# One slot order against another in a hand-ordered mLSTM and mixture-of-experts kernel: down projection ahead of all v batches, factors, route, top-2 and exponentials moved

## The chip, the cores and the metric

One core of a Trainium2 chip runs the whole program. The metric is the time of one execution on the device, in microseconds (us), as the median of several runs. The core has five engines with their own instruction streams: TensorE (PE in the rows, with PEld for its weight loads), VectorE (DVE), ScalarE (ACT), GpSimd (POOL) and SyncE (SP, which here only issues DMAs). Each stream runs in order; the streams meet in semaphores.

## The reference

Token ids of 8 sequences of 2048 tokens become embeddings, then one mLSTM mixer and one mixture-of-experts layer follow, each behind a layernorm and with a residual. All is float32.

```
h = pe[x]                                        # 8 x 2048 x 128
n = layernorm(h); x_m, x_og = split(n @ W_up.T)  # 256 + 256
x_m = silu(causal_conv4(x_m) + conv_b)
q, k, v = x_m @ Wq.T, x_m @ Wk.T, x_m @ Wv.T     # 8 heads of 32
i, f = log(sigmoid(gates of x_m) + 1e-6)
# chunkwise mLSTM: decay matrix from cumulated f and i, running state C, n, m
num = qbar @ C + ((q k^T) * D) @ v ; den = max(|qbar n + rowsum|, exp(-m)) + eps
y = (num / den + skip * x_m) * silu(x_og);  h = h + y @ W_down.T
n = layernorm(h); probs = softmax(n @ Wr.T + br); the two largest are kept
h = h + sum over the two experts of prob * (gelu(n @ W1[e] + b1[e]) @ W2[e] + b2[e])
```

## The kernel before

The program has three parts: tables of the up projection for each of the 1250 vocabulary rows (until about 50 us), the mixer with the routing (until about 1370 us), and the experts and the combination. The change touches only the mixer.

The mixer works in 32 **slots**, one for each `Step(chunk, group)`: 16 chunks of 128 positions, and two groups of 4 sequences (`G` = 4, called batches b = 0 to 3). All five engines walk the same 32 slots, written out one after another by `steps`. The order inside a slot is the order of the calls in each engine's own `slot(st)`; no scheduler is at work. A slot is pipelined over steps: in the slot of `st` the engines finish the attention of `st`, prepare the next step (`nx`: convolution, v, gates, decay factors), close the previous one (`pv`: gating of the output, down projection, residual), normalise and route `pp` (the one before `pv`), and place the tokens of `ppp`.

On TensorE a slot is: `turn_x(nx)` (L612, 8 transposes into the banks PJ[0] and PJ[1]; its second half, k = 1, waits for `top_steps`, which is `keep_logits` on VectorE, since PJ[1] also holds the logits); q and k projections of `st` (L628); transposes of the output, of the gate and of k for `pv` and `st` (L635, L644, L655); `project_vg(nx)` (L670: v and gates, into the two banks OX[0] and OX[1] in turn, so that batch 2 waits for `gates_biased` of batch 0, and batch 3 for that of batch 1); `project_down(pv)` (L679, which needs `y_ready`, the last step of `gate_output` on VectorE); scores of `st` (L695, in two halves of heads, the second pair of the first half waits for `h1_summed`); `rank(ppp)` (L773, L774); `turn_gates(nx)` (L706); four times `attend(st, b)` (L722, L736, L744, L722), with `turn_factors(nx)` (L714), `turn_xn(pp)` (L757, which waits for `cols_kept`, written by `keep_factors` on VectorE) and `route(pp)` (L765) between them.

On VectorE a slot is: `convolve(nx)` (L924 to L931), `gate_output(pv)` (y_s L938, y L943), `weigh_k(st)` (L957), `normalise_rows(pp)` (xn, L1066, which waits for the indirect stores of two steps earlier from the same buffer), `bias_gates(nx)` (L950) for two batches, `choose(ppp)` (L1091 to L1104), `add_residual(pv)` (L968), `bias_gates` for the other two, `weigh_scores(st)` (L986, eight heads in two halves), `gate_rows(nx)` (up to L1002, the row_stab from which the decay matrices are made), `decay_state` (L962), four times `sum_heads(st, b)` (L1019 inter, L1023 osum, L1032 state) with `keep_factors(nx)`, `place_tokens` and `probabilities` of `ppp`, `row_moments(pv)`, and `keep_logits(pp)` with `find_top(pp)` (L1078 to L1084) between them, and `normalise(st)` (den L1038 to L1044, h_tm L1047).

The decay matrices go a way of their own: SyncE stores row_stab of `nx` to memory and loads it back for all 128 partitions (L487, L490), GpSimd masks them (`mask`, two affine selects, L1583), and ScalarE takes their exponentials (`exp_weights`, L1422, two heads at a time: 0 to 1, called EARLY here, 2 to 3, 4 to 5, 6 to 7). GpSimd's slot is: `scale_rows(pp)` (L1589), eight indirect stores of the rows of `ppp.prev` (L1595), four gathers for the gate and four for x (L1558), and `mask(nx)`.

On ScalarE a slot is: `begin_conv(nx)` (L1379), `keep_q` and `keep_k` (L1385, L1390), a table load, `silu_x(nx)` (L1396), a table load, `keep_v` (L1403) for two batches, exponentials, `keep_v` for two batches, gates, exponentials, `exp_rows(nx)` (L1428 to L1431), `keep_xn(pp)` (L1436), and at the end EARLY of `nx`.

Of the kernel before, what the change touches and what calls it, by code (L numbers as in the profile page):

```python
# [27 lines left out]
ACT = mybir.ActivationFunctionType  # L28
# [33 lines left out]
def wait(engine, sem, per_step, step, i):  # L62

    if step.exists:
        engine.wait_ge(sem, per_step * step.n + i)
# [16 lines left out]
def build(nc, x, pe, w_up, w_q, w_k, w_v, w_ig, b_ig, w_fg, b_fg, conv_w, conv_b, skip, w_down, w_r, b_r, w1, b1, w2, b2, out):  # L82
# [8 lines left out]
    G = B // 2  # L91
    KT = INNER // P
# [33 lines left out]
    with ExitStack() as ctx:  # L126
# [10 lines left out]
        SC, PJ, OX = bank[0:4], bank[4:6], bank[6:8]  # L137
# [41 lines left out]
        with ExitStack() as mixer_ctx:  # L179
# [28 lines left out]
            kT = mix("kT", [P, KT, GT])  # L208
# [115 lines left out]
        qk_proj = sem("qk_proj")  # L324
        q_kept = sem("q_kept")
        k_kept = sem("k_kept")
# [127 lines left out]
        def is_last(st):  # L454
            return st is LAST
# [122 lines left out]
        def _(pe_):  # L578
# [137 lines left out]

            def attend(st, b):
                o, i, u = (OX[0], OX[1], PJ[0]) if b % 2 == 0 else (SC[0], SC[1], SC[2])
# [28 lines left out]
                if b == 0:  # L747
                    wait(pe_, sd_ready, NH, st, NH)
                own(1).then_inc(heads_out, 1)

# [25 lines left out]
            def slot(st):  # L776
# [11 lines left out]
                turn_k(st)  # L788
                if not is_last(st):
                    project_vg(nx, (0, 1))  # L790
                if pv.exists:
                    project_down(pv, False)
                if not is_last(st):
                    project_vg(nx, (2, 3))
                score(st, 0)
# [3 lines left out]
                if not is_last(st):  # L799
                    turn_gates(nx)  # L800
                attend(st, 0)
                if not is_last(st):
                    turn_factors(nx)
                attend(st, 1)
                if pp.exists:
                    turn_xn(pp, None if is_last(st) else nx)
                attend(st, 2)
                if pp.exists:
                    route(pp)
                attend(st, 3)  # L810

# [73 lines left out]
        def _(dve):  # L885
# [244 lines left out]
            def slot(st):  # L1130
# [5 lines left out]
                if pv.exists:  # L1136
                    gate_output(pv)
                weigh_k(st)
                if pp.exists:
                    normalise_rows(pp)  # L1140
# [17 lines left out]
                sum_heads(st, 0)  # L1158
                if not is_last(st):
                    keep_factors(nx)  # L1160
                if ppp.exists:
                    place_tokens(ppp)
                    probabilities(ppp)
                sum_heads(st, 1)
                if pv.exists:
                    row_moments(pv)
                sum_heads(st, 2)
                if pp.exists:
                    keep_logits(pp)
                    find_top(pp)  # L1170
                sum_heads(st, 3)
                normalise(st)
# [31 lines left out]
            gate_output(LAST)  # L1204
            add_residual(LAST)
            choose(LAST.prev.prev)
            place_rows(LAST.prev.prev)
# [154 lines left out]
        def _(act):  # L1362
# [23 lines left out]

            def keep_k(st):
                for m in range(KT):
                    wait(act, qk_proj, 2 * KT, st, KT + m + 1)
                    A.activation(kT[:, m, :], SC[2 + m][:, :], ACT.Copy).then_inc(k_kept, 1)  # L1390

# [51 lines left out]
            def slot(st):  # L1443
# [3 lines left out]
                if not is_last(st):  # L1447
                    begin_conv(nx)
                keep_q(st)
                keep_k(st)  # L1450
                if not is_last(st):
                    A.preload_act_table_set("silu_and_others")
                    silu_x(nx)
                    A.preload_act_table_set("natural_log_exp_and_others")
# [14 lines left out]
                if pp.exists:  # L1469
                    keep_xn(pp)  # L1470
                if not is_last(st):
                    exp_weights(nx, range(0, EARLY))

# [7 lines left out]
            exp_rows(first)  # L1481
            exp_weights(first, range(0, EARLY))
            steps(slot, act)
# [194 lines left out]
```

## Time and profile before

| | us |
|---|---|
| median of 3 runs | 1951.14 |
| lowest, highest of them | 1945.39, 1951.54 |
| the profiled execution | 1944.68 |
| its span in the trace | 1942.8 |

TensorE is busy for 1515.1 us of the span, VectorE for 1313.3, GpSimd for 939.9, ScalarE for 835.2. Times inside the trace are counted from the start of the span. In the rows a square bracket says how long the engine had been idle before the piece, and what ended the idle time. A matmul of float32 takes two instructions in the trace, so the counts of TensorE's pieces are twice those of the code.

### The profile page before, as it was taken

To read this page: it belongs to the slowest core of one execution; us is meant where nothing else is said; L and a number is where in the kernel's file an instruction comes from. 1 tells how busy PE (TensorE), PEld (TensorE's weight loads), DVE (VectorE), ACT (ScalarE), POOL (GpSimd) and SP (SyncE) were. 2 spreads that over 40 slices of the span, in tenths; PEclk is the share of its full clock that TensorE was granted. 3 is DMA by queue.
4 is the path that set the end of the run, shared out by engine and by line. 5 is a ranking of instruction groups with operands and counts; after the bars stand their busy time and mean duration, and the time that the engine had idled before them with its cause. 6 is when DMAs were issued, how large, how long until landed. Compare 5 with 4: busy or idle time off the path is not lost. (4 is left out here: it accounts for less than half of the span.)

```text
span 1942.8 us, 34207 instructions
## 1 busy us (share of the span) xinstructions
PE 1515.1 (78%) x10371; PEld 1207.1 (62%) x10371; DVE 1313.3 (68%) x4076; ACT 835.2 (43%) x2062; POOL 939.9 (48%) x945
## 2 busy tenths in 40 slices
PE   2498989889988989899888888888379998885000
PEld 1377767777777767777677776777357775663000
DVE  4277888888878888888888888887633334444222
ACT  1354455544555455544555445552035554442000
POOL 1322355445554555545655455554500007776776
PEclk8698999999999999999999999998579999998555
DMA  3523223232233323332233322332234345774333
GB/s 89 165 81 109 89 96 112 99 131 88 98 108 102 131 94 104 109 125 94 98 110 99 131 89 94 100 110 84 64 121 131 133 140 184 214 214 153 96 105 88
DMA packets 128077, 222.65 MB, mean 115 GB/s; under 512 B 20895, under 2 KB 84677, under 8 KB 123845
## 3 DMA queue, kind: packets, MB, share of 16 engines
q1 hardware_dynamic: 85509, 123.93, 18.4%
q0 software_dynamic: 30912, 76.07, 13.8%
q10 hardware_dynamic: 11520, 20.98, 2.8%
q8 instruction: 69, 1.13, 0.2%
q14 instruction: 67, 0.55, 0.1%
HBM read 160.29 MB, written 60.61 MB: 114 GB/s over the span
## 5 line engine op out<-in xcount | busy, mean ns | idle before, releaser
L1422 ACT ACTIVATE decay<-decay,cols 128x128 f32<-128x128 f32 x1024 | 311.5, 387 | 244.0 <-POOL decay L1583 244.0
L1638 POOL DMA_INDIRECT expert_rows<-slot_out,slot_idx x256 | 244.9, 956 | 279.1 <-issue 278.1
L1583 POOL TENSOR_SCALAR_AFFINE_SELECT decay<-decay 128x2048 f32<-128x2048 f32 x64 | 126.8, 2001 | 463.9 <-DMA decay<-stab_dram 463.9
L722 PE MATMUL bank<-v,decay 128*128 128x132 f32 x2048 | 304.1, 296 | 14.6 <-DVE decay L986 14.6
L1595 POOL DMA_INDIRECT slot_in<-xn,slot_i x256 | 266.5, 1041 | 99.5 <-issue 74.2
L722 PEld LDWEIGHTS bank<-v,decay 128*128 128x128 f32 x2048 | 275.2, 206 | 20.2 <-DVE decay L986 17.8
L986 DVE TENSOR_TENSOR decay<-bank,decay 128x512 f32<-128x512 f32 x256 | 164.5, 684 | 40.9 <-ACT decay L1422 22.4
L860 PE MATMUL bank<-tile_xT,w_now 128*128 128x512 f32 x320 | 163.1, 635 | 27.5 <-DVE tile_xT L1274 26.9
L670 PE MATMUL bank<-wvg,xm 128*128 128x272 f32 x512 | 135.0, 408 | 51.7 <-ACT xm L1396 41.2
L868 PE MATMUL bank<-w_now,hidden 128*128 128x128 f32 x1280 | 156.0, 275 | 0.0
L1558 POOL DMA_INDIRECT x_rows<-table_x,x_idx x132 | 126.1, 955 | 56.6 <-issue 55.0
L1558 POOL DMA_INDIRECT po_rows<-table_po,po_idx x128 | 125.1, 977 | 57.1 <-issue 55.6
L868 PEld LDWEIGHTS bank<-w_now,hidden 128*128 128x128 f32 x1280 | 149.5, 192 | 0.5 <-issue 0.5
L695 PE MATMUL bank<-qT,kT 32*128 32x128 f32 x2048 | 138.2, 295 | 14.0 <-DVE decay L986 11.9
L670 PEld LDWEIGHTS bank<-wvg,xm 128*128 128x128 f32 x512 | 94.3, 194 | 78.0 <-ACT xm L1396 48.7
L695 PEld LDWEIGHTS bank<-qT,kT 32*128 32x128 f32 x2048 | 118.6, 196 | 35.0 <-DVE decay L986 22.5
L628 PE MATMUL bank<-xm,wq 128*128 128x512 f32 x256 | 120.4, 614 | 21.0 <-DVE osum L1023 20.6
L1274 DVE COPY tile_xT<-bank 128x512 f32<-128x512 f32 x80 | 55.2, 690 | 115.7 <-PE bank L851 115.1
L1320 DVE SCALAR_TENSOR_TENSOR mixed<-expert_rows,probs_all,h_again 128x128 f32<-128x128 f32 x128 | 36.6, 347 | 143.0 <-DMA expert_rows<-slot_out,slot_idx 143.0
L931 DVE SCALAR_TENSOR_TENSOR conv<-bank,taps,conv 128x512 f32<-128x512 f32 x192 | 129.4, 744 | 1.1
L1032 DVE TENSOR_TENSOR state<-bank,state_d 32x66 f32<-32x66 f32 x512 | 112.9, 221 | 5.2
L628 PE MATMUL bank<-xm,wk 128*128 128x512 f32 x256 | 115.1, 592 | 0.0
(186 smaller groups left out, 2687.1 us busy)
## 6 DMA issues: line engine op xcount, KB each, us to landing
decay<-stab_dram SPq DMA_DIRECT2D x32, 2048.0 KB, 7.6
tile_rows<-slot_in SPq DMA_DIRECT2D x80, 256.0 KB, 2.7
slot_out<-tile_out ACTq DMA_DIRECT2D x80, 256.0 KB
h<-h_sb SPq DMA_DIRECT2D x32, 256.0 KB
h_again<-h SPq DMA_DIRECT2D x32, 256.0 KB
out<-out_rows SPq DMA_DIRECT2D x32, 256.0 KB, 2.8
slot_in<-xn,slot_i POOLq DMA_INDIRECT x256, 2.2
expert_rows<-slot_out,slot_idx POOLq DMA_INDIRECT x256
```

The costliest lines, as they stand in the source:

```text
L628: last = T.matmul(SC[at + m][:, :], w[:, k, m * P:(m + 1) * P], xm[st.g][:, k, :], start=k == 0, stop=k == KT - 1)
L670: last = T.matmul(OX[b % 2][:, 0:INNER + 2 * NH], xm[st.g][:, k, b * L:(b + 1) * L], wvg[:, k, :], start=k == 0, stop=k == KT - 1)
L695: one = T.matmul(SC[r][:, b * L:(b + 1) * L], kT[rows, k, b * L:(b + 1) * L], qT[rows, k, b * L:(b + 1) * L], start=True, stop=True)
L722: last = T.matmul(o[:, k * HPK * E1:(k + 1) * HPK * E1], decay[st.g][:, b * NH + k * HPK + r, 0:L], v1[st.g][:, b, k, r, :, :].rearrange(" ...
L860: T.matmul(bank[2 + 2 * t.g + k][:, :], w1_now[t.g][:, k * P:(k + 1) * P], tile_xT[t.g][:, :], start=True, stop=True).then_inc(hidden_out, 1)
L868: last = T.matmul(bank[6 + t.g][:, r * P:(r + 1) * P], hidden[t.g][:, k, r * P:(r + 1) * P], w2_now[t.g][:, k, :], start=k == 0, stop=k == ...
L931: V.scalar_tensor_tensor(at, PJ[k][:, :].rearrange("p (b t) -> p b t", b=G), taps[:, k, TAPS - 1 - by:TAPS - by], at, ALU.mult, ALU.add).t ...
L986: V.tensor_tensor(e, SC[r][:, :].rearrange("p (b t) -> p b t", b=G), e, ALU.mult).then_inc(sd_ready, 1)
L1422: last = A.activation(e, e, ACT.Exp, bias=cols[st.g][:, 0, b * NH + h:b * NH + h + 1])
L1558: Q.indirect_dma_start(out=rows[st.g][:, b, :], out_offset=None, in_=table[:, :], in_offset=bass.IndirectOffsetOnAxis(ap=idx[st.g][:, b:b ...
L1595: Q.indirect_dma_start(out=slot_in[:, :], out_offset=bass.IndirectOffsetOnAxis(ap=slot_i[st.g][:, j:j + 1], axis=0), in_=xn[st.g][:, j % G ...
L1638: Q.indirect_dma_start(out=expert_rows[st.g][:, j, :], out_offset=None, in_=slot_out[0:rows, :], in_offset=bass.IndirectOffsetOnAxis(ap=sl ...
```

## The change

Eight moves, and no instruction more or less:

- TensorE: `project_down(pv)` stands ahead of all four batches of `project_vg(nx)`, which go in one piece. `turn_factors(nx)` stands behind `attend(st, 1)` instead of `attend(st, 0)`. `route(pp)` stands inside `attend(st, 3)`, ahead of its last four matmuls.
- VectorE: `find_top` is taken one slot later, behind `weigh_k`, now for `ppp`. `keep_factors(nx)` stands behind `sum_heads(st, 1)`. `keep_logits(pp)` stands behind `sum_heads(st, 3)`. In the tail `find_top` of the third step from the end is added.
- ScalarE: EARLY of a step is taken in its own slot, behind `begin_conv`, instead of at the end of the slot before. The first table load stands between the two halves of `keep_k`.

```diff
-            def attend(st, b):
+            def attend(st, b, between=None):
...
+                if between is not None:
+                    between()
                 own(1).then_inc(heads_out, 1)
...
                 turn_k(st)
-                if not is_last(st):
-                    project_vg(nx, (0, 1))
                 if pv.exists:
                     project_down(pv, False)
                 if not is_last(st):
-                    project_vg(nx, (2, 3))
+                    project_vg(nx, range(G))
...
                 attend(st, 0)
+                attend(st, 1)
                 if not is_last(st):
                     turn_factors(nx)
-                attend(st, 1)
+                attend(st, 2)
                 if pp.exists:
                     turn_xn(pp, None if is_last(st) else nx)
-                attend(st, 2)
-                if pp.exists:
-                    route(pp)
-                attend(st, 3)
+                attend(st, 3, lambda: route(pp) if pp.exists else None)
...
                 weigh_k(st)
+                if ppp.exists:
+                    find_top(ppp)
...
                 sum_heads(st, 0)
-                if not is_last(st):
-                    keep_factors(nx)
...
                 sum_heads(st, 1)
+                if not is_last(st):
+                    keep_factors(nx)
...
                 sum_heads(st, 2)
+                sum_heads(st, 3)
                 if pp.exists:
                     keep_logits(pp)
-                    find_top(pp)
-                sum_heads(st, 3)
                 normalise(st)
...
             add_residual(LAST)
+            find_top(LAST.prev.prev)
...
-            def keep_k(st):
-                for m in range(KT):
-                    wait(act, qk_proj, 2 * KT, st, KT + m + 1)
-                    A.activation(kT[:, m, :], SC[2 + m][:, :], ACT.Copy).then_inc(k_kept, 1)
+            def keep_k(st, m):
+                wait(act, qk_proj, 2 * KT, st, KT + m + 1)
+                A.activation(kT[:, m, :], SC[2 + m][:, :], ACT.Copy).then_inc(k_kept, 1)
...
+                exp_weights(st, range(0, EARLY))
                 keep_q(st)
-                keep_k(st)
+                keep_k(st, 0)
                 if not is_last(st):
                     A.preload_act_table_set("silu_and_others")
+                keep_k(st, 1)
+                if not is_last(st):
                     silu_x(nx)
...
-                if not is_last(st):
-                    exp_weights(nx, range(0, EARLY))
```

TensorE around the end of the attention and the start of the next slot, before (L757 are the transposes of xn, L765 the router's logits, L612 the transposes of x):

```order
L722 MATMUL bank<-v,decay 128x132 x4
L714 MATMUL bank<-ident,row_f 128x32 x5
L722 MATMUL bank<-v,decay 128x132 x4
L736 MATMUL bank<-state,qT 128x132 x2
L744 MATMUL bank<-v,k_tm 128x132 x2
L722 MATMUL bank<-v,decay 128x132 x4
L757 MATMUL bank<-ident,xn 128x128 x4
```

and now:

```order
L722 MATMUL bank<-v,decay 128x132 x8
L736 MATMUL bank<-state,qT 128x132 x2
L744 MATMUL bank<-v,k_tm 128x132 x2
L722 MATMUL bank<-v,decay 128x132 x4
L714 MATMUL bank<-ident,row_f 128x32 x5
L722 MATMUL bank<-v,decay 128x132 x4
```

One whole `attend` now stands between the first one and the transposes of the factors.

VectorE from the last but one `sum_heads` to the weighing of k, before:

```order
L1032 TENSOR_TENSOR state<-bank,state_d 32x2x33 x4
L1071 TENSOR_TENSOR logits<-bank,brb 128x32
L1078 MAX top_v<-logits 128x8 x4
L1082 MAX_INDEX top_i<-top_v,logits 128x8 x4
L1084 TENSOR_TENSOR below_top<-top_v 128x32
L1019 TENSOR_TENSOR inter<-bank,cols 128x264
L1023 TENSOR_TENSOR osum<-bank,inter 128x264
L1032 TENSOR_TENSOR state<-bank,state_d 32x2x33 x4
L1038 SCALAR_TENSOR_TENSOR den<-osum 128x32
```

and now, where the line numbers behind the first move are lower by 2:

```order
L1030 TENSOR_TENSOR state<-bank,state_d 32x2x33 x4
L1017 TENSOR_TENSOR inter<-bank,cols 128x264
L1021 TENSOR_TENSOR osum<-bank,inter 128x264
L1030 TENSOR_TENSOR state<-bank,state_d 32x2x33 x4
L1069 TENSOR_TENSOR logits<-bank,brb 128x32
L1036 SCALAR_TENSOR_TENSOR den<-osum 128x32
```

The search for the top two is gone from here (it stands behind k_tm, L955, in the next slot), and the logits are kept behind the last state instead of ahead of it.

ScalarE at the start of a slot, before (decay is EARLY, conv is `begin_conv`):

```order
L1422 ACTIVATE decay0<-decay0,cols0 128x128 x8
L1379 ACTIVATE conv1<-bank4,taps 128x4x128
L1379 ACTIVATE conv1<-bank5,taps 128x4x128
L1385 ACTIVATE qT<-bank0 128x512
L1385 ACTIVATE qT<-bank1 128x512
L1390 ACTIVATE kT<-bank2 128x512
L1390 ACTIVATE kT<-bank3 128x512
L1452 ACT_TABLE_LOAD
L1396 ACTIVATE xm1<-conv1,convb 128x512 x2
```

and now:

```order
L1379 ACTIVATE conv1<-bank4,taps 128x4x128
L1379 ACTIVATE conv1<-bank5,taps 128x4x128
L1421 ACTIVATE decay0<-decay0,cols0 128x128 x8
L1385 ACTIVATE qT<-bank0 128x512
L1385 ACTIVATE qT<-bank1 128x512
L1389 ACTIVATE kT<-bank2 128x512
L1452 ACT_TABLE_LOAD
L1389 ACTIVATE kT<-bank3 128x512
L1395 ACTIVATE xm1<-conv1,convb 128x512 x2
```

The start of the convolution no longer stands behind the exponentials, and the table load lies between the two copies of k.

## Rows read from the trace of the kernel before

**Rows 1.** Busy time by window, slot by slot; engines, then PEclk, DMA share, GB/s
```profile
120.02:160.45 40.43, 34.27 (x250) 27.86 (x249) 30.18 (x76) 19.70 (x52) 12.82 (x13) 0.96 0.28 92
...
758.53:797.96 39.43, 34.34 (x265) 28.08 (x264) 34.76 (x111) 20.72 (x54) 19.51 (x21) 1.00 0.32 108
...
1242.54:1283.90 41.36, 35.96 (x266) 29.58 (x265) 34.10 (x112) 20.54 (x54) 22.70 (x23) 0.96 0.31 103
```

**Rows 2.** Timeline of TensorE in one slot: start, length, instruction
```profile
760.95 3.67 PE L628 MATMUL bank<-xm,wq 128*128 128x512 f32 x8 [1.38 <-DVE osum L1023]
...
771.39 2.10 PE L670 MATMUL bank<-wvg,xm 128*128 128x272 f32 x8 [0.71 <-ACT xm L1396]
...
785.22 1.17 PE L722 MATMUL bank<-v,decay 128*128 128x132 f32 x8 [0.98 <-DVE decay L986]
788.01 0.47 PE L714 MATMUL bank<-ident,row_f 32*128 32x32 f32 x5 [1.62 <-issue]
```

**Rows 3.** Timeline of VectorE, the same slot and the start of the next
```profile
757.10 0.37 DVE L1078 MAX8 top_v<-logits 128x8 f32<-128x8 f32 x4
...
758.14 1.85 DVE L1084 TENSOR_TENSOR below_top<-top_v 128x32 f32<-128x32 f32 x1
...
760.37 0.43 DVE L1023 TENSOR_TENSOR osum<-bank,inter 128x264 f32<-128x264 f32 x1
...
761.67 0.21 DVE L1038 SCALAR_TENSOR_TENSOR den<-osum 128x32 f32<-128x32 f32 x1
...
771.04 1.28 DVE L957 TENSOR_TENSOR k_tm<-bank,cols 128x512 f32<-128x512 f32 x2
772.55 1.11 DVE L1066 TENSOR_SCALAR xn<-h_sb,ln_mv,ln_rstd 128x128 f32<-128x128 f32 x4 [0.23 <-DMA slot_in<-xn,slot_i]
...
778.30 2.48 DVE L986 TENSOR_TENSOR decay<-bank,decay 128x512 f32<-128x512 f32 x4 [0.56 <-PE bank L695]
...
786.42 0.27 DVE L1002 TENSOR_TENSOR row_stab<-row_b,row_m 32x128 f32<-32x128 f32 x1
...
789.72 0.32 DVE L1009 COPY cols<-bank 128x160 f32<-128x160 f32 x1
...
801.77 1.22 DVE L1047 TENSOR_TENSOR h_tm<-osum,den 128x1024 f32<-128x1024 f32 x1
```

**Rows 4.** Timeline of ScalarE in that slot: heads 2 and 3
```profile
773.81 2.43 ACT L1422 ACTIVATE decay<-decay,cols 128x128 f32<-128x128 f32 x8
```

**Rows 5.** Timeline of GpSimd, the same stretch
```profile
759.92 1.05 POOL L1589 TENSOR_TENSOR ln_rstd<-ln_var,minus_half 128x4 f32<-128x4 f32 x1
...
796.87 3.96 POOL L1583 TENSOR_SCALAR_AFFINE_SELECT decay<-decay 128x2048 f32<-128x2048 f32 x2 [14.20 <-DMA decay<-stab_dram]
800.81 1.05 POOL L1589 TENSOR_TENSOR ln_rstd<-ln_var,minus_half 128x4 f32<-128x4 f32 x1
802.06 1.85 POOL L1595 DMA_INDIRECT slot_in<-xn,slot_i  x1 [0.20 <-issue]
```

**Rows 6.** Timeline of SyncE's queue: the load of the decay rows
```profile
788.17 0.33 SPq L490 DMA_DIRECT2D decay<-stab_dram  x1
```

**Rows 7.** The page's DMA issues: KB each, us from issue to landing
```profile
decay<-stab_dram SPq DMA_DIRECT2D x32, 2048.0 KB, 7.6
```

**Rows 8.** Timeline of VectorE in the slot that begins at 797.96
```profile
814.21 1.11 DVE L1066 TENSOR_SCALAR xn<-h_sb,ln_mv,ln_rstd 128x128 f32<-128x128 f32 x4 [1.54 <-DMA slot_in<-xn,slot_i]
...
818.81 1.29 DVE L986 TENSOR_TENSOR decay<-bank,decay 128x512 f32<-128x512 f32 x2 [0.56 <-PE bank L695]
```

**Rows 9.** Timeline of TensorE in the same slot
```profile
811.15 2.10 PE L670 MATMUL bank<-wvg,xm 128*128 128x272 f32 x8 [1.47 <-ACT xm L1396]
...
815.55 2.07 PE L670 MATMUL bank<-wvg,xm 128*128 128x272 f32 x8 [0.52 <-DVE gates L950]
```

**Rows 10.** Instructions of line 1038: shortest, median, longest in ns
```profile
L1038 DVE SCALAR_TENSOR_TENSOR den<-osum x32: 213/273/1816, 121.6 to 1362.4; 128x32 f32<-128x32 f32 x32
```

**Rows 11.** Timeline of TensorE in the first slot
```profile
93.64 1.94 PE L655 MATMUL bank<-ident,kT 128*128 128x128 f32 x8 [8.07 <-DVE conv L931]
```

More of the change, by code:

```diff
@@ L1481, in _ @@
             exp_rows(first)
-            exp_weights(first, range(0, EARLY))
             steps(slot, act)
```

## The prediction

> **What bounds the kernel now.** I read the windows first, slot by slot. The mixer's slots follow each other every 40.13 us: 29 of them lie between 120.02 and 1283.90 [rows 1]. In the slot from 758.53 TensorE works for 34.34 of 39.43 us with the granted clock at 1.00, which is 2.4 GHz; in the last row the clock is 0.96, a mean of 2.4 and some 1.2 GHz, and the same instructions take 35.96 us, 1.6 more. So TensorE is the engine with the most work, and the question is where it stands still. Its timeline [rows 2] shows that in this slot: 1.38 us ahead of the q projection (for osum of the last batch), 0.71 ahead of v (for silu on ScalarE), 0.98 inside the first attend (for the weighed scores) and 1.62 ahead of the factors. Next I read whom it waits for. On VectorE [rows 3] the last osum starts at 760.37, behind find_top (757.10 to 759.99), of which below_top alone takes 1.85 us.
>
> Then I looked for a second loop that closes once a slot, since idle time on GpSimd may be hidden latency. There is one, and it is nearly as long as the slot. I call it the **mask loop**:
> - first weighing of scores to row_stab: 778.30 to 786.69, 8.39 [rows 3];
> - row_stab to the load's issue: 788.17, 1.48 [rows 3, 6]; issue to landing, 7.6 in the median [rows 7]; then some 0.1 to the mask (taken, not shown);
> - two affine selects, 3.96 [rows 5];
> - end of the mask to xn: scale_rows, eight indirect stores, the last one's landing. 759.92 to 772.55 is 12.63, 800.81 to 814.21 is 13.40 [rows 3, 5, 8];
> - xn to the next first weighing, where xn is what came last: 814.21 to 818.81, 4.60 [rows 8]. In between TensorE waited 0.52 for the gates [rows 9], since v of batch 2 needs the bank that VectorE frees behind xn.
>
> The sum is 38.8 to 39.5. GpSimd's 14.20 us of idle time [rows 5] are therefore not slack: they are the load's latency inside the loop.
>
> **The change part by part.** I lay out one slot at full clock, with t = 0 at the start of turn_x, from the rows of the slot at 758.53.
>
> *Logits behind the last state.* The second half of turn_x waits for keep_logits. Before, it was long done; now it follows the last osum and state. The last osum starts 0.2 after t = 0 (an estimate: turn_x follows the same matmuls that osum waits for). From osum to the instruction behind the states is 1.30 (760.37 to 761.67), the logits are of den's size, 0.21, and TensorE reacts 0.15 later (osum ends 760.80, q starts 760.95) [rows 2, 3]. So the second half starts at 1.84. The first ends at some 0.45 (four transposes; eight took 1.94 at half clock [rows 11]). **Added: a wait of 1.40. Removed: the wait of 1.38**, since find_top no longer stands ahead of osum. Nothing is gained here: the wait changes its cause.
>
> *Down ahead of v.* q starts at 2.28. From q to weigh_k it took 10.09 (760.95 to 771.04) [rows 2, 3], and y is ready then; down starts at 12.6, where v started at 12.86 (771.39). TensorE waits some 0.8 for y instead of 0.71 for silu. In the late slots the wait for silu was 1.47 [rows 9]; begin_conv ahead of EARLY and the earlier table load take away that excess. v now ends at 18.26 with down, if nothing stops it.
>
> *v in one go.* ScalarE copies v of batches 0 and 1, then does 2.43 of exponentials [rows 4], then batches 2 and 3. With v starting at 14.4 instead of 12.86 the second copy ends at some 16.9, the exponentials at 19.2, the other two copies at 19.9, and the first weighing starts at 20.15 instead of 19.77 (778.30): **+0.38**, the first two parts included.
>
> *Factors, route, keep_factors.* The 1.62 ahead of the factors goes: a whole attend covers it (24 instructions at the 0.113 that the piece at 785.22 gives: 2.72). What is late next is turn_xn, which waits for cols. TensorE is there at 786.13 + 2.72 + 0.39 + 2.72 = 791.96 in the times of the rows. cols was kept up to 790.0; behind place_tokens and probabilities (seven small instructions, some 1.2) and sum_heads(1) (inter 0.45, then 1.30) it is kept up to 792.9, so TensorE waits 1.07 with the reaction. Route only changes places, 0.8 before and after. From the first attend's end to the next turn_x I get 10.86 instead of 11.83: **-0.97**.
>
> So **TensorE's own loop is 39.43 + 0.38 - 0.97 = 38.84**.
>
> *find_top in its new place.* It costs 1.04 + 0.19 = 1.23 there (757.10 to 758.14, below_top at its undisturbed length, estimated from den's 0.21). It stands ahead of xn, from 13.65 to 14.9. xn comes at the mask's end plus 13.4, and the mask ends later in a shorter slot: 8.39 + 1.48 + 7.6 + 0.1 + 3.96 after the weighing at 20.15 is 41.7, at t = 2.8 of the next slot. So xn is at 16.2 or later, and find_top is hidden in that wait. Without that cover it would cost 1.23 per slot, 37 us.
>
> *The mask against normalise.* The mask now covers -1.1 to 2.8, and den starts at 1.6. An op with two SBUF inputs does not start under an affine select here: den took 1816 ns once, 213 at best [rows 10], and below_top 1.85 [rows 3]. normalise then starts at the mask's end, h_tm 0.9 later. The convolution still ends before y_s is due unless the mask ends after 3.35, so I cost this at 0, at most 0.7 per slot. But h_tm then always meets GpSimd's first store: with h_tm at 801.77 that took 1.85 instead of 1.05 [rows 3, 5]. So 13.40 is the value, not 12.63. The Trainium skill (SBUF — State Buffer, Who interferes with whom) has a DVE instruction with two SBUF inputs contend only with a GpSimd instruction that reads SBUF, and infers that descriptor generation needs the write interface and is left alone; by it the loop would keep its 12.63 and the sum would be some 23 us better. The row speaks against it.
>
> **The mask loop is then 39.5** and longer than TensorE's 38.84. No part of the change shortens it: weighing to row_stab, the load, the mask, the stores and xn to weighing stand as before. In it TensorE has 0.7 of slack, where before the two loops were about equal (39.43 and 38.8 to 39.5).
>
> *The sum.* Before, the slot takes 40.13, some 0.7 over the longer loop: the landing varies, and stretches at 1.2 GHz stop an attend phase now and then. With 0.7 of slack on TensorE I take half of that excess off and forecast 39.5 + 0.3 = 39.8. That is 0.33 less, times 30 slots, **10 us**. The first slot wins up to 2 (TensorE stood 8.07 for a convolution that waited behind EARLY [rows 11]), the tail loses find_top's 1.23: -1 in all. The profiled execution took 1944.68, which gives 1934. It was on the low side of the runs: the four known times have a mean of 1948, and the forecast for a median is **1938**, 0.7% under 1951.14.
>
> **The rivals.**
> - *The mask loop does not bind* (faster): with mask end to xn at 12.63 it is 38.8, and TensorE's own loop sets the pace, 38.84 + 0.2: 1.1 per slot, 33 us less, 1916. The Trainium skill's rule above would end here. For it: 12.63 stands in several slots. Against it: those are slots whose mask ended early.
> - *Given back* (no change): the excess of 0.7 stays, since each slot's landing passes straight into a loop that now always binds: 39.5 + 0.7, 40.2, which is 1950. For it: before, a late mask in one slot was followed by slots in which TensorE was last, so both loops shared the noise.
> - *Half clock at the projections* (slower): the wait of 1.40 is now in every slot, followed by 0.8 and by the wait for the gates. If the granted clock falls to 1.2 GHz behind them in most slots, q and k (7 us of matmuls) and the transposes lengthen by 1.6, as the last of [rows 1] has it against the second. It decides from the point where this exceeds TensorE's slack of 0.7: then the slot is 38.84 + 1.6 + 0.3 = 40.7, 0.6 more than now, 18 us in all, 1966. Against it: 1.38 stood there before, in a slot at 1.00.
> - *The mask ends after 3.35* in most slots (landing over 8.2): y_s comes 0.7 late, but xn at 16.8 is later still. It would add nothing by itself; it goes with "given back".
>
> **How the numbers follow.** The forecast (1929 to 1944) 0.46, faster still 0.16, given back (1944 to 1954) 0.22, slower 0.16. A measurement here can tell 0.3% from no change, 6 us; that puts faster at 0.62, same at 0.21, slower at 0.17. The range, 1918 to 1958, reaches into both rivals and leaves a fifth out.
>
> **What would show it.** Right: the wait ahead of q gone and one of 1.2 to 1.6 inside turn_x, ended by the logits; no wait ahead of the factors but one of about 1 ahead of turn_xn; VectorE waiting 1 to 2 us for the indirect stores ahead of xn in nearly every slot, and v on TensorE waiting for the gates; mask end to xn at 13.4; slots of 39.8. Wrong: slots under 39.3 with xn not waiting (the mask loop shorter than I sum it), find_top on the path, or TensorE's busy time per slot up by over 1 us.

## The result, and the profile after

| us | before | changed |
|---|---|---|
| median of the runs | 1948.27 | 1920.76 |
| lowest, highest (4 runs each) | 1941.71, 1951.54 | 1918.01, 1924.18 |
| span of the profiled execution | 1942.8 | 1918.3 |
| mean granted clock | 0.897 | 0.906 |

The ratio is 0.9864, with a 95% interval of 0.983 to 0.9897: 1.4% faster. That is the right sign and in the range, but 17 us under the forecast of 1938.

Slot by slot, the windows of the changed kernel:

```profile
118.02:157.23 39.21, 34.07 (x250) 27.54 (x248) 30.82 (x76) 19.72 (x52) 12.85 (x12) 0.96 0.28 95
352.44:391.28 38.84, 34.80 (x265) 28.07 (x264) 32.93 (x110) 20.60 (x54) 20.59 (x21) 1.00 0.33 110
1219.08:1259.67 40.59, 36.03 (x265) 29.45 (x264) 34.49 (x110) 20.90 (x54) 23.33 (x22) 0.96 0.31 105
```

Against [rows 1]: the same 29 slots lie between 118.02 and 1259.67, 1141.65 us instead of 1163.88. So of the 24.5 us of span 2.0 were won before the first of them and 22.2 in them, 0.77 per slot; all that follows gave 0.3. The slot at 352.44 is a full-clock slot at TensorE's own pace. Its timeline answers to [rows 2] and [rows 9]:

```profile
354.35 0.63 PE L612 MATMUL bank<-ident,x_rows 128*128 128x128 f32 x4 [1.31 <-DVE logits L1069]
354.82 3.60 PE L628 MATMUL bank<-xm,wq 128*128 128x512 f32 x8
...
364.98 2.05 PE L679 MATMUL bank<-wd,y 128*128 128x128 f32 x16 [0.51 <-DVE y L941]
366.87 4.15 PE L670 MATMUL bank<-wvg,xm 128*128 128x272 f32 x16
...
379.20 2.07 PE L722 MATMUL bank<-v,decay 128*128 128x132 f32 x16 [0.98 <-DVE decay L984]
...
383.00 0.49 PE L714 MATMUL bank<-ident,row_f 32*128 32x32 f32 x5
...
387.22 0.63 PE L759 MATMUL bank<-ident,xn 128*128 128x128 f32 x4 [0.82 <-DVE cols L1007]
```

The wait ahead of q is now inside turn_x, the one ahead of the factors (1.62 before) is gone, and a wait of 0.82 for cols stands ahead of turn_xn. Over all slots, TensorE's groups of the changed kernel (busy, mean ns, then idle time ahead and by whom it ended) say the same:

```profile
L670 PE MATMUL bank<-wvg,xm 128*128 128x272 f32 x512 | 133.8, 408 | 21.3 <-DVE gates L948 15.0 <-ACT xm L1395 6.1
L679 PE MATMUL bank<-wd,y 128*128 128x128 f32 x512 | 68.9, 290 | 19.2 <-DVE y L941 19.2
L612 PE MATMUL bank<-ident,x_rows 128*128 128x128 f32 x256 | 40.4, 285 | 59.8 <-DVE logits L1069 36.7 <-DMA x_rows<-table_x,x_idx 23.1
L759 PE MATMUL bank<-ident,xn 128*128 128x128 f32 x128 | 21.0, 288 | 23.9 <-DVE cols L1007 17.7 <-DVE xn L1064 6.2
L714 PE MATMUL bank<-ident,row_f 32*128 32x32 f32 x160 | 16.0, 228 | 3.0 <-ACT row_f L1430 3.0
```

In most slots, though, the mask loop is last. The slot that begins at 746.68 shows it whole: first GpSimd's timeline, then VectorE's.

```profile
744.92 3.97 POOL L1582 TENSOR_SCALAR_AFFINE_SELECT decay<-decay 128x2048 f32<-128x2048 f32 x2 [11.74 <-DMA decay<-stab_dram]
748.86 1.05 POOL L1588 TENSOR_TENSOR ln_rstd<-ln_var,minus_half 128x4 f32<-128x4 f32 x1
750.11 1.85 POOL L1594 DMA_INDIRECT slot_in<-xn,slot_i  x1 [0.20 <-issue]
...
783.94 3.96 POOL L1582 TENSOR_SCALAR_AFFINE_SELECT decay<-decay 128x2048 f32<-128x2048 f32 x2 [11.55 <-DMA decay<-stab_dram]
```

```profile
748.36 0.60 DVE L1036 SCALAR_TENSOR_TENSOR den<-osum 128x32 f32<-128x32 f32 x1
...
749.82 1.23 DVE L1045 TENSOR_TENSOR h_tm<-osum,den 128x1024 f32<-128x1024 f32 x1
...
761.66 0.17 DVE L1082 TENSOR_TENSOR below_top<-top_v 128x32 f32<-128x32 f32 x1
762.26 1.11 DVE L1064 TENSOR_SCALAR xn<-h_sb,ln_mv,ln_rstd 128x128 f32<-128x128 f32 x4 [0.44 <-DMA slot_in<-xn,slot_i]
...
766.81 2.48 DVE L984 TENSOR_TENSOR decay<-bank,decay 128x512 f32<-128x512 f32 x4 [0.20 <-PE bank L695]
...
774.93 0.27 DVE L1000 TENSOR_TENSOR row_stab<-row_b,row_m 32x128 f32<-32x128 f32 x1
```

Read it around: the mask ends at 748.88, xn starts 13.38 later, the weighing 4.55 behind xn, row_stab is done 8.39 behind that (775.20), the next mask starts 8.74 later. The page's DMA line for the load, against 7.6 in [rows 7]:

```profile
decay<-stab_dram SPq DMA_DIRECT2D x32, 2048.0 KB, 7.1
```

Over the slots from 196.28 on, mask end to xn is 13.38 to 13.44 in 21 of 26 (counted from the start of scale_rows, 0.02 before the mask's recorded end), xn to the weighing usually 4.54, the weighing to row_stab 8.39, row_stab to the mask 9.04 on the mean, and the mask 3.97. That sums to 39.33, and the mean slot is 39.32. Links measured all the way around add up to the slot whatever binds. What speaks for this loop is that its links, the load apart, stand at their shortest in most slots, and that xn waits for its stores in all but one of them (0.38 to 2.06 us).

### The profile page after: what moved, and what is told of

It is laid out like the page before. It is cut to its first block and busy times, and to the rows that moved or that the text cites. A ratio compares the mean times of both kernels' runs of the same rounds, so it can differ in the third digit from the quotient of the medians.

```text
span 1918.3 us, 34176 instructions
## 1 busy us (share of the span) xinstructions
PE 1503.9 (78%) x10371; PEld 1188.9 (62%) x10371; DVE 1302.2 (68%) x4076; ACT 835.5 (44%) x2062; POOL 949.3 (49%) x945
## 5 line engine op out<-in xcount | busy, mean ns | idle before, releaser
L1594 POOL DMA_INDIRECT slot_in<-xn,slot_i x256 | 275.5, 1076 | 101.0 <-issue 74.2
L1421 ACT ACTIVATE decay<-decay,cols 128x128 f32<-128x128 f32 x1024 | 311.2, 387 | 19.6 <-POOL decay L1582 19.5
L722 PE MATMUL bank<-v,decay 128*128 128x132 f32 x2048 | 289.2, 289 | 15.4 <-DVE decay L984 15.4
L722 PEld LDWEIGHTS bank<-v,decay 128*128 128x128 f32 x2048 | 262.3, 199 | 21.1 <-DVE decay L984 18.8
L984 DVE TENSOR_TENSOR decay<-bank,decay 128x512 f32<-128x512 f32 x256 | 164.4, 684 | 30.9 <-ACT decay L1421 22.2
L695 PE MATMUL bank<-qT,kT 32*128 32x128 f32 x2048 | 137.6, 292 | 16.7 <-DVE decay L984 11.5
L1379 ACT ACTIVATE conv<-bank,taps 128x512 f32<-128x512 f32 x64 | 44.0, 691 | 173.8 <-PE bank L612 173.7
```

Of the source, the lines that this page charges most:

```text
L695: one = T.matmul(SC[r][:, b * L:(b + 1) * L], kT[rows, k, b * L:(b + 1) * L], qT[rows, k, b * L:(b + 1) * L], start=True, stop=True)
L722: last = T.matmul(o[:, k * HPK * E1:(k + 1) * HPK * E1], decay[st.g][:, b * NH + k * HPK + r, 0:L], v1[st.g][:, b, k, r, :, :].rearrange(" ...
L984: V.tensor_tensor(e, SC[r][:, :].rearrange("p (b t) -> p b t", b=G), e, ALU.mult).then_inc(sd_ready, 1)
L1421: last = A.activation(e, e, ACT.Exp, bias=cols[st.g][:, 0, b * NH + h:b * NH + h + 1])
L1594: Q.indirect_dma_start(out=slot_in[:, :], out_offset=bass.IndirectOffsetOnAxis(ap=slot_i[st.g][:, j:j + 1], axis=0), in_=xn[st.g][:, j % G ...
```

## The experiments

Each kernel is the changed one with the edit shown, unless it says otherwise. "Slot" is the mean length of the same 28 slots in the trace, "load" the mean time from row_stab's end to the mask's start.

| kernel | median | ratio to before, 95% | slot | load |
|---|---|---|---|---|
| before | 1948 to 1952 | 1 | 40.09 | 9.32 |
| changed | 1920.76 | 0.9864 (0.983, 0.9897) | 39.32 | 9.04 |
| changed again | 1925.09 | 0.987 (0.9831, 0.9909) | 39.38 | 9.13 |
| e5: factors back | 1946.03 | 0.9981 (0.9963, 1.0) | 40.12 | 9.43 |
| e6: find_top back | 1936.3 | 0.9938 (0.992, 0.9956) | 40.01 | 9.15 |
| e12: e6, below_top moved | 1912.66 | 0.9808 (0.977, 0.9846) | 38.93 | 9.13 |
| e7: ScalarE's order back | 1939.91 | 0.9952 (0.9933, 0.9972) | 39.88 | 9.11 |
| e4: down back | 1928.05 | 0.9876 (0.9837, 0.9914) | 39.62 | 9.29 |
| e8: before, down moved | 1962.29 | 1.0053 (1.0025, 1.0082) | 40.73 | 9.45 |
| e1: logits earlier | 1924.96 | 0.9858 (0.9817, 0.9898) | 39.43 | 9.29 |
| e2: four xn buffers | 1912.89 | 0.9799 (0.976, 0.9838) | 39.18 | 9.32 |
| e10: before, four xn buffers | 1933.09 | 0.9924 (0.9899, 0.995) | 39.87 | 9.41 |
| e3: e1 and e2 | 1887.63 | 0.9672 (0.9634, 0.9711) | 38.32 | 9.41 |
| e11: e3, EARLY = 3 | 1871.77 | 0.9597 (0.9555, 0.9638) | 37.74 | 9.19 |

Where I give a difference to the changed kernel in us, it is against 1923, the mean of its two medians.

My theory: the mask loop sets the pace, TensorE's own loop is 0.5 shorter, and the change won because it shortened TensorE's, mostly at the factors. The rival: the waits on TensorE, the new one of 1.3 among them, are still what costs.

**e1, the logits ahead of the last sum.**

```diff
                 sum_heads(st, 2)
-                sum_heads(st, 3)
                 if pp.exists:
                     keep_logits(pp)
+                sum_heads(st, 3)
```

> The changed kernel with keep_logits(pp) ahead of sum_heads(3) instead of behind it; all else as changed. The trace of the changed kernel has a wait of 1.4 us inside turn_x in every slot (q starts at 2.38 after turn_x instead of 0.9). Theory A (the mask loop sets the pace: 8.4 weighing to row_stab, 9.0 to the mask, 3.96 mask, 13.4 to xn, 4.55 to the next weighing = 39.3): the 1.4 us are taken off a loop that does not bind; slots stay at 39.1 to 39.4, the time within 6 us of the changed kernel (1915 to 1922), and TensorE waits longer for the gates instead (L670). Theory B (TensorE's own loop of 38.85 sets the pace): each slot loses 1.4, some 40 us, 1880.

The wait in turn_x went (q starts at 0.87 of the slot instead of 2.37) and nothing was won: mask end to xn and xn to the weighing kept their lengths. The wait of 1.3 stands beside the mask loop.

**e2, four buffers for xn**, so that xn waits for stores of two steps earlier than now. The indices of the stores (slot_i) keep two buffers and wait for their own stores.

```diff
-            xn = [mix(f"xn{g}", [P, G, D]) for g in range(2)]
+            xn = [mix(f"xn{g}", [P, G, D]) for g in range(4)]
...
-                wait_dma(dve, scattered, st.before, TOP * G)
+                wait_dma(dve, scattered, st.before.before, TOP * G)
```

> The changed kernel with four buffers for xn instead of two, so that normalise_rows waits for stores of four steps earlier instead of those just issued; slot_i keeps two buffers and waits for its own stores at place_tokens, long done. Theory A (mask loop binds): it is open now, slots fall to TensorE's own 38.85, 0.45 per slot, 14 us: 1907. Theory B (TensorE's own loop binds): no change beyond 3 us.

xn now starts at 14.72 of the slot and no longer hangs on the mask, and 10 us went, so this link does set the pace. But the slots alternate between 38.85 and 39.5 to 39.7, and the mean granted clock fell from 0.906 to 0.887. Two neighbouring slots in the windows:

```profile
390.42:430.13 39.71, 37.66 (x265) 31.29 (x264) 34.58 (x110) 20.65 (x54) 23.42 (x23) 0.91 0.32 107
351.57:390.42 38.85, 36.21 (x265) 29.80 (x264) 32.88 (x110) 20.59 (x54) 18.85 (x21) 0.96 0.33 110
```

The longer one has 1.45 us more of TensorE's busy time at a lower clock: scores and attends ran partly at half clock. Over the whole run the scores take 157.3 us instead of 137.6. That is where the rest of the expected 14 went.

**e3, e1 and e2 together.**

> Both together: logits ahead of the last sum_heads, and four buffers for xn. Theory A: only now the wait inside turn_x counts: 38.85 - 1.4 plus some 0.4 for normalise behind the mask = 37.9 per slot, 43 us under the changed kernel, 1878; more than the sum of the two alone (0 and 14). Theory B: the same as the logits alone, 1880, and the buffers add nothing.

0.9672, more than the two alone (0.9858 and 0.9799 against 0.9864): with xn freed, TensorE was last, and then its wait did cost. What binds now is a third loop, here in VectorE's timeline of the slot at 427.43, where the mask ended at 430.30:

```profile
429.00 1.36 DVE L1036 SCALAR_TENSOR_TENSOR den<-osum 128x32 f32<-128x32 f32 x1
...
432.74 4.04 DVE L929 SCALAR_TENSOR_TENSOR conv<-bank,taps,conv 128x512 f32<-128x512 f32 x6
436.70 1.40 DVE L936 SCALAR_TENSOR_TENSOR y_s<-xm,skipc,bank 128x512 f32<-128x512 f32 x2
438.01 1.28 DVE L941 TENSOR_TENSOR y<-y_s,bank 128x512 f32<-128x512 f32 x2
```

den is held until the mask's end, and the convolution, y_s, y, the down projection, v and the weighing follow from there without a gap.

**e11, e3 with three heads' exponentials early**, so that one head's instead of two stand between ScalarE's copies of v.

```diff
-        EARLY = 2
+        EARLY = 3
```

> The changed kernel with four buffers for xn, keep_logits behind the last sum, and EARLY = 3 in place of 2, so that ScalarE makes three heads' exponentials ahead of q^T and only one between its copies of v. Nothing is left out. Theory A (in that kernel the weighing of the queries waits for the copy of v, which stands behind two exponentials on ScalarE, and the ring through the weighing sets the slot): the weighing starts about 0.35 us sooner behind the scores, the mean slot goes from 38.3 to about 38.0, and the time from 1888 to about 1877 us. Rival: the third exponential ahead of q^T delays the copies of q and k by about 0.6 us, with them the update behind k^T, and the slot stays at 38.3 or gets longer: 1886 to 1900 us.

The link was there, and its size was right: mask end to weighing is 16.00 in the usual slot instead of 16.35. The load was 0.22 shorter in this trace, which nothing in the edit explains, so some 6 of the 16 us may not be its. This is the fastest version: 4.0% under the kernel before, 2.7% under the changed one.

**e4, v in two pieces around the down projection again.**

```diff
+                    project_vg(nx, (0, 1))
...
-                    project_vg(nx, range(G))
+                    project_vg(nx, (2, 3))
```

> The changed kernel with v of batches 0 and 1 ahead of the down projection and 2 and 3 behind it, as before. Theory A: xn still comes last in most slots, and from xn on the slot is the same in both orders (v of batches 2 and 3, scores, weighing 4.55 to 4.60 later), so within 4 us of the changed kernel: the part named in the title of the change is worth nothing here. Theory C (the new order of down and v is what won): back by 10 us or more.

The interval covers the changed kernel's ratio. The part that gives the change its name is worth 0.1%, if anything. The slot is 0.30 longer, but the load is 0.25 longer too, and mask end to xn and xn to the weighing have nearly kept their lengths.

**e8, the kernel before with that part alone.**

> The kernel before with one edit: the down projection directly behind k^T, and the four batches of v in one go behind it. Nothing is left out. Theory A (the down projection starts earlier than y_s is there, and waits; TensorE loses what the two batches of v covered, but the slot is set elsewhere): no gain, 0 to +6 us against the kernel before, that is a ratio of 1.000 to 1.003, with a wait in front of the down projection. Rival (h and with it the chain to xn comes sooner, so that the wait ahead of xn's turn shrinks): 3 to 10 us faster, a ratio of 0.995 to 0.998.

Slower by 0.5%, 10 us, and more than either theory had. TensorE's timeline in one slot and, below it, its groups:

```profile
218.14 3.33 PE L679 MATMUL bank<-wd,y 128*128 128x128 f32 x16 [1.85 <-DVE y L941]
221.26 4.28 PE L670 MATMUL bank<-wvg,xm 128*128 128x272 f32 x16
```

```profile
L679 PE MATMUL bank<-wd,y 128*128 128x128 f32 x512 | 77.8, 315 | 39.2 <-DVE y L941 39.2
```

The down projection waits for y, which comes late because ScalarE's exponentials still stand ahead of begin_conv (e7, with the same order on ScalarE, has this wait of 1.85 too). Behind the wait it takes 3.33 here instead of 2.05. A wait of 1.7 to 1.85 stands in 16 of 29 slots, and in 8 of them the down projection is lengthened (2.58 to 3.78). The windows put the granted clock of that slot at 0.88 and TensorE's busy time at 39.0, against 36.1 in a slot at 0.96:

```profile
205.21:246.74 41.53, 38.99 (x266) 32.62 (x265) 33.54 (x111) 20.30 (x54) 13.92 (x14) 0.88 0.26 90
287.02:326.45 39.43, 36.10 (x265) 29.83 (x264) 34.55 (x111) 20.49 (x54) 20.87 (x22) 0.96 0.32 108
```

Over the whole run TensorE is busy 1555.7 us instead of 1515.1; the scores behind take 155.0 instead of 138.2. So the titled part costs 0.5% alone, and next to nothing (e4) once the other edits have brought y forward. No run shows it to gain.

**e5, turn_factors behind the first attend and keep_factors behind the first sum again.**

```diff
                 attend(st, 0)
-                attend(st, 1)
                 if not is_last(st):
                     turn_factors(nx)
+                attend(st, 1)
...
                 sum_heads(st, 0)
+                if not is_last(st):
+                    keep_factors(nx)
...
                 sum_heads(st, 1)
-                if not is_last(st):
-                    keep_factors(nx)
```

> The changed kernel with turn_factors between attend 0 and 1 and keep_factors behind sum_heads(0) again. Theory A: TensorE waits 1.6 ahead of the factors again and no longer 1.07 ahead of turn_xn, 0.97 more in its own loop, 39.8; that is now longer than the mask loop (39.3), so slots of 39.9 to 40.2 and 20 to 25 us lost: 1943. This is then the part that carries the gain. Rival (the gain came from another part): within 6 us of the changed kernel.

Nearly the whole gain goes: 0.9981. TensorE's groups:

```profile
L759 PE MATMUL bank<-ident,xn 128*128 128x128 f32 x128 | 20.2, 283 | 6.2 <-DVE xn L1064 6.2
L714 PE MATMUL bank<-ident,row_f 32*128 32x32 f32 x160 | 15.2, 223 | 40.7 <-issue 37.5 <-ACT row_f L1430 3.0
```

37.5 us of waiting ahead of the factors are back and 17.7 ahead of turn_xn gone. TensorE's own loop is 39.50 in undisturbed slots, over the mask loop's 39.3, and 41.15 in others. TensorE's timeline in one of these, behind the wait for the factors:

```profile
589.73 0.46 PE L714 MATMUL bank<-ident,row_f 32*128 32x32 f32 x5 [1.62 <-issue]
...
591.88 1.09 PE L744 MATMUL bank<-v,k_tm 128*128 128x132 f32 x4
592.76 2.90 PE L722 MATMUL bank<-v,decay 128*128 128x132 f32 x16
```

The 16 matmuls at 592.76 take 2.90; the 16 at 379.20 in the changed kernel take 2.07. So some of these slots also lose clock. Whether the wait is what costs it, these runs don't show: e2 lost clock without a wait ahead of the factors.

**e6, find_top whole between the sums of heads 2 and 3 again.**

```diff
                 weigh_k(st)
-                if ppp.exists:
-                    find_top(ppp)
...
-                sum_heads(st, 3)
                 if pp.exists:
                     keep_logits(pp)
+                    find_top(pp)
+                sum_heads(st, 3)
```

> The changed kernel with keep_logits and find_top of pp between sum_heads(2) and sum_heads(3) again (and no find_top in the tail). Theory A: the wait of 1.4 inside turn_x becomes one ahead of q, of the same size or up to 1 us longer where below_top meets the mask; the mask loop sets the pace, so the time is within 6 us of the changed kernel. Rival: find_top was on the path to osum in every slot, and its move won over 1 us per slot, so over 25 us come back.

Theory A's sign, but 13 us instead of 6. GpSimd's, VectorE's and TensorE's timelines at the start of one slot say why:

```profile
552.35 3.96 POOL L1580 TENSOR_SCALAR_AFFINE_SELECT decay<-decay 128x2048 f32<-128x2048 f32 x2 [14.76 <-DMA decay<-stab_dram]
```

```profile
554.55 1.80 DVE L1082 TENSOR_TENSOR below_top<-top_v 128x32 f32<-128x32 f32 x1
...
556.73 0.43 DVE L1021 TENSOR_TENSOR osum<-bank,inter 128x264 f32<-128x264 f32 x1
```

```profile
557.31 1.10 PE L628 MATMUL bank<-xm,wq 128*128 128x512 f32 x2 [2.60 <-DVE osum L1021]
```

below_top compares two operands in SBUF; it starts at 554.55 and comes out at 556.35, as the mask ends (556.31). osum and q hang on it, so q follows the mask's end by 1.0, here and in 20 more of the 29 slots: a loop of its own. From q to the weighing it is then 17.5, 8.39 to row_stab, 9.2 of load, 3.97 of mask and the 1.0, together 40.1.

A second cost stands beside it. In 6 of the 29 slots the q projection takes 5.33 to 5.37 instead of 3.67, at half clock for part of it, as in the slot at 715.78:

```profile
718.84 5.37 PE L628 MATMUL bank<-xm,wq 128*128 128x512 f32 x8 [2.02 <-DVE osum L1021]
```

The granted clock from 715.78 to 730.00 is 0.88. That is 10 us of TensorE's time in all, and these slots are 41.4 to 42.4 long. The waits ahead of q in them are 1.9 to 2.2, and waits of the same size stand ahead of q at full clock in other slots (2.08 at 434.21, then 3.67).

**e12, e6 with below_top alone moved to behind weigh_k.**

> The kernel with find_top back between the sums of heads 2 and 3, but its last part, the comparison below_top of two operands in SBUF, alone moved to behind weigh_k. Nothing is left out. Theory A (what made that kernel dear is that below_top was held until GpSimd's mask had ended, with osum and so q behind it): q starts at 1.7 us of the slot or sooner and no longer hangs on the end of the mask, the mean slot is 39.3 to 39.5 us in place of 40.0, and the time is 1921 to 1927 us. Rival (max and max_index ahead of the last sum are what costs, by their own length): the time stays at 1932 to 1940 us.

That one instruction was the cause: 24 us come back, q starts at 1.54. The kernel even beats the changed one, which neither theory had. With q at 1.54 instead of 2.38 its shortest slots, at TensorE's own pace, are 38.1 instead of 38.85, so there was room for a shorter mask loop. GpSimd and VectorE at the start of one of its slots of 38.1:

```profile
699.03 3.97 POOL L1586 TENSOR_SCALAR_AFFINE_SELECT decay<-decay 128x2048 f32<-128x2048 f32 x2 [11.35 <-DMA decay<-stab_dram]
...
704.22 1.05 POOL L1598 DMA_INDIRECT slot_in<-xn,slot_i  x1 [0.20 <-issue]
```

```profile
704.50 1.23 DVE L1045 TENSOR_TENSOR h_tm<-osum,den 128x1024 f32<-128x1024 f32 x1
```

max and max_index now hold normalise back, here by 0.6, so h_tm starts after GpSimd's first store and not before it. The store takes 1.05 instead of 1.85, and mask end to xn is 12.6 in half the slots. This reading was made after the result; no run moved h_tm alone.

**e7, ScalarE's order of before** (EARLY at the end of the slot, both copies of k ahead of the table load).

```diff
-                exp_weights(st, range(0, EARLY))
                 keep_q(st)
...
                 if pp.exists:
                     keep_xn(pp)
+                if not is_last(st):
+                    exp_weights(nx, range(0, EARLY))
```

> The changed kernel with ScalarE's order of before: EARLY at the end of the slot before, ahead of begin_conv, and the table load behind both copies of k. Theory A: the convolution starts 3.7 after the mask's end instead of 2.1, y_s up to 0.9 later than 9.88, but xn (mask end plus 13.4) still comes later than what hangs on it, so 0 to 0.2 per slot, and 3 to 4 us in the first two slots: 3 to 9 us slower than changed. Rival (these moves win the time): 15 us or more back.

17 us slower than the changed kernel, where I had expected at most 9. ScalarE's timeline in a slot with a late mask (end 841.51), and VectorE's:

```profile
841.61 2.44 ACT L1421 ACTIVATE decay<-decay,cols 128x128 f32<-128x128 f32 x8 [6.03 <-POOL decay L1583]
843.96 1.24 ACT L1379 ACTIVATE conv<-bank,taps 128x512 f32<-128x512 f32 x2
```

```profile
845.60 4.04 DVE L929 SCALAR_TENSOR_TENSOR conv<-bank,taps,conv 128x512 f32<-128x512 f32 x6
...
855.64 1.24 DVE L1064 TENSOR_SCALAR xn<-h_sb,ln_mv,ln_rstd 128x128 f32<-128x128 f32 x4 [1.17 <-DMA slot_in<-xn,slot_i]
```

The exponentials wait for the mask, begin_conv for them, and the whole convolution starts 1.64 us later behind the mask than in the changed kernel (3.74 against 2.10). With e3's 16.35 from mask end to weighing that makes 18.0. So it measures in the usual slot, and that is only 0.09 more than by way of xn (13.37 + 4.54), a loop of 39.4 instead of 39.3. In the slot shown it isn't the convolution that comes last: xn still waits 1.17 for its stores, which landed late.

More than half of the 17 us is lost at the start. The first three slots of this stretch take 44.6, 43.7 and 43.0 against 42.4, 39.2 and 39.1 in the changed kernel, so that the next one begins at 205.81 instead of 196.28. No rows are stored yet there, so xn waits for nothing, and the way through the convolution comes last: mask end to the weighing is 20.9 and 19.6 in the slots from 119.16 and 162.81, against 17.6 and 16.1. From 205.81 on the mean slot is 39.62 against 39.34. Of these 0.28, 0.20 lie between mask end and xn, whose stores land late in 6 of 26 slots (14.0 to 15.2); whether ScalarE's order brings that on, no run shows.

**e10, the kernel before with four buffers for xn.**

> The kernel before with four buffers for xn. Theory A: before, the two loops were about equal (39.4 and 39.5), so opening the mask loop alone wins only what their unevenness costs, 0.2 to 0.4 per slot, 6 to 12 us. Rival (only the mask loop bound before, too): slots fall as far as with the changed kernel, 20 us or more.

15 us, between the two. Before the change xn's wait was on the path in part of the slots: mask end to xn is 13.38 to 13.40 in 10 of 26 and 12.62 to 12.69 in 8. The loop of e6 was there before, too: in 8 of 29 slots q starts 1.0 behind the mask's end.

**The changed kernel again.**

> The changed kernel once more, nothing left out or altered, for a second trace of it beside the other three. The time should be 1918 to 1925 us and TensorE's mean slot 39.3 to 39.5 us. What is open is the load of the decay: from row_stab to the start of the mask it took 9.04 us on the mean in the first trace of this kernel, and 9.1 to 9.4 in every other trace. If that was chance, it is 9.2 to 9.3 here; if the order of the changed kernel is what shortens the load, it is again 9.0 to 9.1.

1925.09 and 39.38: the median of the changed kernel is known to some 4 us. The load is 9.13 here and 9.04 in the first trace; the kernels of this table lie between 9.04 and 9.45, and the same kernel differs by 0.1. Whether the order of a slot shortens the load stays open.

## Why the prediction was right, and where it missed

- **The mask loop binds.** Right: 39.3 by its links, 39.32 measured, and e1 (no gain from a wait removed on TensorE) with e2 and e10 (a gain from a link cut) show it by experiment.
- **Mask end to xn is 13.40, not 12.63.** Right: 13.39 in nearly every slot, first store 1.85. By the Trainium skill (SBUF — State Buffer, Who interferes with whom), descriptor generation is left alone by an operation like h_tm, an inference that would have ended at 1916. The trace doesn't agree where h_tm runs first. The same section says that issue order decides who blocks. There the trace agrees by half: e12 has the pair the other way round, and its store is not lengthened, but h_tm isn't held by the store either (1.23).
- **Logits behind the last state: nothing.** Right: 1.31 waited against 1.40, and e1 took it away for nothing.
- **Down ahead of v: nothing by itself.** Right by e4. Down started at 12.54 (12.6 said), v at 14.43 (14.4).
- **TensorE's own loop is 38.84.** It measured 38.85, but two terms missed and cancelled. The weighing starts at 19.84, not 20.15: 0.07 later than before instead of 0.38. And the factors' move gives 0.66 instead of 0.97: from the second piece of the attends to turn_x it is 12.74 before (785.22 to 797.96) and 12.08 now (379.20 to 391.28), as cols came 0.2 later than I had summed.
- **find_top hidden ahead of xn.** Right: below_top takes 0.17 there, and xn still waits for its DMA, 0.4 to 0.9 in most slots where 1 to 2 were said.
- **find_top's and ScalarE's moves: no gain per slot of their own.** Missed. e6 and e7 show 13 and 17 us once each is undone. For find_top it was the cost: "at its undisturbed length" holds for below_top in its new place, but in the old one the mask holds it, and q with it, in a loop of 40.1 that is not among the prediction's loops. For ScalarE's moves most of the cost lies in the first slots (9.5 us in the traces), for which the prediction had "up to 2". What each would have won alone on the kernel before, no run shows.
- **The excess of 0.3 over the longer loop: wrong.** This is the mis-sized term. It measured about 0 (39.32 against 39.33 by the links). I took half of the 0.7 of before as remaining. But where one loop always binds, the slots' mean is the mean of its links, late landings included. An excess comes from slots in which another loop takes over, and with 0.5 us of room on TensorE there were few. "Given back", which kept all 0.7, falls with it.
- **The load.** I put 9.2 from row_stab to the mask; 9.04 came. With xn to weighing 0.06 shorter that makes 0.2 per slot.
- **The sum.** Per slot 0.77 went instead of 0.33, which is 13 us in 29 slots. The first slots gave 2.0, as much as I had put at most, and the tail cost nothing instead of 1.2: 1 more. The remaining 3 are what I added because the profiled execution of before was on the low side.
- **Half clock at the projections.** Didn't happen here: q takes 3.60 at 354.82 behind the wait of 1.31. But it exists: in e6 q takes 1.7 longer in 6 slots, and the rival had 1.6. e8, e2 and e5 show it in other stages.

## What to carry to other kernels

Sum every loop that closes once per iteration, through all engines and DMAs, and order them. An edit is worth the distance down to the next loop, so edits are not additive: undone one by one, the parts here cost 23, 13, 17 and at most 5 us of a gain of 27, and two edits beyond it gave nothing and 10 alone but 35 together. Here the slot took the mean of the loop that binds and no more once the other had 0.5 us of room. With loops of about equal length, as before, it took some 0.6 more than the longer one. And look at the first iterations by themselves: there another loop can bind than in the steady state.

## What the runs showed of the hardware

- A small operation on VectorE with both inputs in SBUF doesn't come out while one of GpSimd's affine selects runs: below_top 1.80 instead of 0.18, den 1.36 and up to 2.04 instead of 0.2. It ends with the select that was running. The mask is two of them, and in the kernel before 16 of 24 held below_tops came out at the end of the first, 2 us before the mask's end. In the profile this is a long instruction and not a wait.
- GpSimd's indirect store is held in a like way by VectorE's h_tm (1.23 us), if h_tm came first. The store then ended 2.1 us after h_tm's start, however late it began: it took 2.02 when it began 0.13 after h_tm, 1.85 at 0.29, 1.60 at 0.54, 1.27 at 0.81. When the store began first, both kept about their lengths (1.05, and 1.22 to 1.27 for h_tm).
- Idle time of 1.3 ahead of q was followed by matmuls at full clock. 1.7 to 1.85 ahead of the down projection was followed by a lengthened one in 8 of 16 slots of e8, and 1.9 to 2.2 ahead of q by a lengthened q in 6 slots of e6 and not in others. What decides between the two, these runs don't show.
